# Transposed keys copied by VectorE, a late exponential, fewer small sums and another order of TensorE's work around an attention stage

## The chip, the cores and the metric

The kernel runs on the 8 cores of one Trainium2 chip, with the same program on each; no core talks to another. The metric is the device time of one execution in microseconds, taken from the slowest core.

## The reference

The input x has 2 batches of 1024 tokens of width 128. Each `norm` is a layer normalisation over the width, without weights. `ffn` is a mixture of 4 experts (128 to 512 to 128) with the top two of the router's logits; `attn` is attention of a batch with itself, in which small probabilities are cut out and come back only as their sum:

```
def attn(x, W):                                   # x: (2, 1024, 128)
    probs = softmax(x @ x.T / sqrt(128))          # 1024 x 1024 per batch
    small = probs < 0.01
    vac   = where(small, probs, 0).sum(-1)        # one number per row
    keep  = where(small, 0, probs)
    keep  = keep / (keep.sum(-1) + 1e-9)
    return keep @ x + 0.01 * (vac broadcast over the width) @ W.T

x = x + 0.5 * ffn(norm(x))
x = x + attn(norm(x), W)
x = x + 0.5 * ffn(norm(x))
```

## The kernel before

**What a core does.** Each core owns 256 of a batch's 1024 tokens, in two row tiles of 128, and gives out only those. The first feed-forward layer and its normalisation are computed by each core for all 1024 tokens (8 tiles), because all are keys of its attention. Then come attention for its two row tiles (`q` is 0 or 1) and the second feed-forward layer for the same two tiles. The file is one program with a part for each engine; the order on an engine is the order of the text, and semaphores are waited for in between. Nothing is planned by the machine: the order around the change is written out by hand.

**Keys in three parts.** `PARTS` splits the 8 key tiles into part 0 (tiles 0 to 3, keys 0 to 511), part 1 (tiles 4 and 5) and part 2, called `END` (tiles 6 and 7). The parts become ready one after the other, as the first feed-forward layer ends. For each part `normed_T` (L548) transposes the normalised tiles `aN` on TensorE into PSUM, `aT_copy` (L767, ScalarE) copies them to `aT`, and `scores(c, q)` (L562) multiplies the row tile q with part c. `exp(c, q)` (L771, ScalarE) takes the exponentials with their row sums. ScalarE's order is L821 to L835: a table load, the copy of part 0, the normalisation of part 1 (L759, two tiles), exp(0,0), the copy of part 1, exp(0,1), the copy of END, exp(1,0), exp(END,0), exp(1,1), exp(END,1), then the five copies of kept scores.

**The end of the first feed-forward layer.** Tiles 4 to 7 are finished by rows: `rows_down(u, tiles)` (L443) multiplies the hidden units u with the down weights for the named tiles, and VectorE adds the result with its gate into X (`residual_by_rows`, L1087). The last two units, `END_UNITS`, give tiles 6 (t = 0) and 7 (t = 1). TensorE's order before (L633 to L648): both units for t = 0, the transpositions of part 0, both units for t = 1, the wide scores (0,0) and (0,1), the transpositions of part 1, a row sum of W (L535), the transpositions of END, then the scores (1,0), (END,0), (1,1), (END,1), then `WARM_FOR_MASK` matmuls on a tile of zeros (`keep_warm`, L590).

**Masks and sums.** On VectorE, `early_sum` (L1137) adds the row sums of parts 0 and 1, `threshold` (L1143) adds that of END and multiplies by 0.01. `keep(q, i)` (L1150) sets every exponential below the threshold to zero and sums the rest, piece by piece: row tile 0 has three pieces (256, 256 and 512 keys), row tile 1 two of 512. `full_sum` (L1157) makes the sum and its reciprocal, `kept_sums` (L1164) the sum of the kept, the vacuum's share and the reciprocal of the denominator. `attention_vacuum` (L1178) adds the vacuum's part to X, `attention_out` (L1184) the attended part. Each mask is transposed piece by piece (`kept_T`, L571), copied by ScalarE (`keptT_copy`, L776) and multiplied with the keys (`attend`, L579).

**Behind attention.** `own_norm_start` (L1191) begins the last normalisation of a row tile; POOL makes the reciprocal root (L875), VectorE normalises (L927), TensorE transposes (`x_T(OWN_PART)`, L492), VectorE copies the first tile (L933), and the matmuls of the second feed-forward layer begin with `own_ups` (L416). The transposition stands inside the last attention matmuls: TensorE's queue has `attend(1, 1)` up to the last key tile, `x_T(OWN_PART)`, then the last key tile (L658 to L660).

Of the kernel before, what the change touches and what calls it, by code (L numbers as in the profile page):

```python
# [7 lines left out]
ALU = mybir.AluOpType  # L8
# [3 lines left out]
P = 128  # L12
# [8 lines left out]
OT = 2  # L21
# [13 lines left out]
def build(nc, data, out):  # L35

    E, H, D, NT = 4, 4 * P, P, 8
    HT = H // P
    K = E * HT
    N = NT * P  # L40
# [52 lines left out]
    ADDS_OF_FIRST = 4  # L93


    WARM_FOR_MASK, WARM_FOR_COPY = 5, 2

    OWN_EARLY = 3
    OWN_AHEAD = 2
# [26 lines left out]
    with ExitStack() as ctx:  # L126
        def sb(name, shape, dt=F32):
            return ctx.enter_context(nc.sbuf_tensor(name, shape, dt))
# [27 lines left out]
        before = sb("before", [P, E, E])  # L156
        neg_mean_rstd = sb("neg_mean_rstd", [P, OT])
        c_exp, c_sum, y_shift = sb("c_exp", [P, E]), sb("c_sum", [P, 1]), sb("y_shift", [P, E])
        w_sum_all = sb("w_sum_all", [P, D])
        warm = sb("warm", [P, GW], F32R)  # L160
        table_warm, exp_warm = sb("table_warm", [P, 1]), sb("exp_warm", [P, 1])

# [6 lines left out]
        class Norm:  # L169
# [30 lines left out]
        expS, kept = sb("expS", [P, OT, N]), sb("kept", [P, OT, N])  # L200
        keptT = sb("keptT", [P, OT, N])
        Z_part, kept_part = sb("Z_part", [P, OT, NPART]), sb("kept_part", [P, OT, NPART])
        Z_early, Z, Z_thresh, kept_sum, inv_Z, vac, vac_share, den, inv_den = (
            sb(n, [P, OT]) for n in ("Z_early", "Z", "Z_thresh", "kept_sum", "inv_Z", "vac", "vac_share", "den", "inv_den"))

        h_ps = ctx.enter_context(nc.psum_tensor("h_ps", [P, NBUF, GW], F32))
        y_ps = ctx.enter_context(nc.psum_tensor("y_ps", [P, YBUF, GW], F32))
# [39 lines left out]
        def keys(c):  # L247

            return slice(PARTS[c][0] * P, (PARTS[c][0] + PARTS[c][1]) * P)
# [53 lines left out]
        def aT_ps_of(c):  # L303

            return (prep_ps[:], y_ps[:, 0, :], y_ps[:, 1, :])[c][:, 0:PARTS[c][1] * P]
# [12 lines left out]
            return bank[:, 0:PARTS[c][1] * P]  # L318

        SCORE_ORDER = [(0, q) for q in range(OT)] + [(c, q) for q in range(OT) for c in range(1, NPART)]  # L320
        EXP_ORDER = [(0, 0), (0, 1), (1, 0), (END, 0), (1, 1), (END, 1)]

        def scored(c, q):

# [61 lines left out]
        def _(pe):  # L386
# [56 lines left out]
            def rows_down(u, tiles):  # L443

                _, _, ks, _, n, share = UNITS[u]
                for t in tiles:
                    for i, k in enumerate(ks):
                        last = mm(rows_ps(share, t), h_full[:, u % NBUF, i * n + t * P:i * n + (t + 1) * P], w2_raw[:, k, :],  # L448
                                  start=(k % HT == 0 and (t == 0 or share in (LAST_ROW_SHARE, LAST_SHARE))),
                                  stop=(k % HT == HT - 1 and (t == n // P - 1 or share in (LAST_ROW_SHARE, LAST_SHARE))))  # L450
                    if u == len(UNITS) - 1 and t < OT - 1:
                        last.then_inc(own_rows_ps, 1)
                    if u == END_UNITS[-1] and t < OT - 1:
                        last.then_inc(end_rows_ps, 1)
                if OT - 1 in tiles:
                    last.then_inc(h_used, 1)
# [122 lines left out]
            def attend(q, i, *part):  # L579
                first, end = part or PIECES[q][i]  # L580
                if first == PIECES[q][i][0]:
                    pe.wait_ge(keptT_done, piece_count(q, i))
                if i == 0:
                    pe.wait_ge(*((w_sum_done, 1) if q == 0 else (exp_done, OT * NPART)))
                for at in range(first, end, P):
                    last = mm(att_ps(q), keptT[:, q, at:at + P], aN[:, at // P, :], start=(at == 0), stop=(at + P == N))  # L586
                if end == N:
                    last.then_inc(att_ps_done, 1)
# [43 lines left out]

            rows_bank_free(LAST_ROW_SHARE)  # L633
            pe.wait_ge(h_gelu, FFN1_UNITS)
            for u in END_UNITS:
                rows_down(u, range(OT - 1))
            normed_T(0)
            for u in END_UNITS:
                rows_down(u, range(OT - 1, OT))
            for c, q in SCORE_ORDER[:OT]:  # L640
                scores(c, q)
            normed_T(1)
# [12 lines left out]
            attend(0, 2)  # L655
            kept_T(1, 1)
            attend(1, 0)
            attend(1, 1, N // 2, N - P)  # L658
            x_T(OWN_PART)
            attend(1, 1, N - P, N)  # L660

            own_ups(0)
            rows_bank_free(OWN_SHARE)
# [22 lines left out]
        def _(act):  # L686
            def copy(dst, src):
                return nc.scalar.activation(dst, src, ACT.Copy)  # L688
# [75 lines left out]
                    nc.scalar.activation(aN[:, t, :], X[:, t, :], ACT.Identity, bias=neg_mean_rstd[:, t - first:t - first + 1],  # L764
                                         scale=att_norm.rstd[:, t:t + 1]).then_inc(part1_done, 1)

            def aT_copy(c):  # L767
                act.wait_ge(aT_ps, c + 1)
                copy(aT[:, keys(c)], aT_ps_of(c)).then_inc(aT_done, 1)

            def exp(c, q):  # L771
                act.wait_ge(score_ps, scored(c, q))
                nc.scalar.activation(expS[:, q, keys(c)], scores_at(c, q), ACT.Exp, scale=SCALE,  # L773
                                     accum_out=Z_part[:, q, c:c + 1]).then_inc(exp_done, 1)

            def keptT_copy(q, i):  # L776
                act.wait_ge(keptT_ps, piece_count(q, i))
                first, end = PIECES[q][i]
                copy(keptT[:, q, first:end], piece_ps(q, i)).then_inc(keptT_done, 1)
# [39 lines left out]
                    copy(shift_all[:].rearrange("p e d -> p (e d)"), prep_ps[:]).then_inc(shift_done, 1)  # L819

            load_exp_table()  # L821
            aT_copy(0)
            normalise_part1()
            exp(0, 0)
            aT_copy(1)
            exp(0, 1)
            aT_copy(END)
            exp(1, 0)
            exp(END, 0)
            exp(1, 1)  # L830
            exp(END, 1)
            for q in range(OT):
                for i in range(len(PIECES[q])):
                    keptT_copy(q, i)
            load_gelu_table()  # L835
            for u in range(OWN_AHEAD):
                early_gelu(FFN1_UNITS + u, 0)
# [76 lines left out]
        def _(dve):  # L914
# [12 lines left out]
            def normalise(norm, dst, part, first, n):  # L927
                dve.wait_ge(norm.rstd_done, part)
                for t in range(first, first + n):
                    ve.tensor_scalar(dst[:, t, :], X[:, t, :], norm.mean_var[:, t, 0:1], norm.rstd[:, t:t + 1],  # L930
                                     ALU.subtract, ALU.mult).then_inc(norm.y_done, 1)
# [200 lines left out]

            def W_row_sum_copy():
                dve.wait_ge(w_sum_ps, 1)
                ve.tensor_scalar(w_sum_all[:], y_ps[:, 2, 0:D], 0.01, None, ALU.mult).then_inc(w_sum_done, 1)

            def early_sum(q):  # L1137

                dve.wait_ge(exp_done, exp_count(END - 1, q))
                ve.tensor_tensor(Z_early[:, q:q + 1], Z_part[:, q, 0:1], Z_part[:, q, 1:2],  # L1140
                                 ALU.add).then_inc(z_early_done, 1)
# [22 lines left out]
            def kept_sums(q):  # L1164

                one = slice(q, q + 1)
                dve.wait_ge(kept_done, piece_count(q, len(PIECES[q]) - 1))
                ve.tensor_reduce(kept_sum[:, one], kept_part[:, q, 0:len(PIECES[q])], AX.X, ALU.add).then_inc(att_small[q], 1)
                dve.wait_ge(att_small[q], 3)
                ve.tensor_tensor(vac[:, one], Z[:, one], kept_sum[:, one], ALU.subtract).then_inc(att_small[q], 1)  # L1170
                ve.scalar_tensor_tensor(out=den[:, one], in0=Z[:, one], scalar=SUM_EPS, in1=kept_sum[:, one],
                                        op0=ALU.mult, op1=ALU.add).then_inc(att_small[q], 1)
                dve.wait_ge(att_small[q], 4)
                ve.tensor_tensor(vac_share[:, one], vac[:, one], inv_Z[:, one], ALU.mult).then_inc(att_small[q], 1)
                dve.wait_ge(att_small[q], 5)
                ve.reciprocal(inv_den[:, one], den[:, one]).then_inc(att_small[q], 1)

            def attention_vacuum(q):  # L1178
                dve.wait_ge(w_sum_done, 1)
                dve.wait_ge(att_small[q], 6)  # L1180
                ve.scalar_tensor_tensor(out=X[:, q, :], in0=w_sum_all[:], scalar=vac_share[:, q:q + 1], in1=X[:, q, :],
                                        op0=ALU.mult, op1=ALU.add).then_inc(att_vac, 1)

            def attention_out(q):  # L1184
                dve.wait_ge(att_vac, q + 1)
                dve.wait_ge(att_small[q], 7)
                dve.wait_ge(att_ps_done, q + 1)
                ve.scalar_tensor_tensor(out=X[:, q, :], in0=att_ps(q), scalar=inv_den[:, q:q + 1], in1=X[:, q, :],
                                        op0=ALU.mult, op1=ALU.add).then_inc(att_out, 1)
# [102 lines left out]
            norm_var(att_norm, end_tile + 1, 1, end_tile + 1)  # L1292
            for c in range(2, len(ATT_NORMS)):
                normalise(att_norm, aN, c + 1, *ATT_NORMS[c])
            W_row_sum_copy()
            early_sum(0)

            threshold(0)
            keep(0, 0)
            keep(0, 1)  # L1300
            early_sum(1)
            keep(0, 2)
            threshold(1)
            full_sum(0)
            keep(1, 0)
            kept_sums(0)
            attention_vacuum(0)
            keep(1, 1)
            full_sum(1)
            attention_out(0)  # L1310
            own_norm_start(0)
            kept_sums(1)
            normalise(ffn_norm, ffn_normed, OWN_PART + 1, 0, 1)
            attention_vacuum(1)
# [61 lines left out]
```

## Time and profile before

| what | value |
|---|---|
| median of 3 runs | 91.46 us (91.03 to 91.62) |
| the profiled execution | 92.05 us |
| its span, slowest core (core 5) | 90.3 us |
| spans of the other cores | 88.5 to 89.3 us |
| mean granted TensorE clock, core 5 | 1.000 |
| TensorE (PE) busy | 84.5 us, 94% |
| VectorE (DVE) busy | 65.9 us, 73% |
| ScalarE (ACT) busy | 58.8 us, 65% |
| GpSimd (POOL) busy | 20.6 us, 23% |

The times are of the device; the span runs from the first to the last instruction of the core and is shorter than the execution's time by what lies around it. PE is TensorE's matmul, PEld its weight load, which overlaps PE. A transposition of one tile is one matmul, an fp32 product is two passes (two matmul instructions), so that `x8` for L448 is four products. Ends of matmuls are modelled. A value in square brackets behind a row is the idle time of the engine ahead of it and what ended that.

### The profile page before, as it was taken

How to read it: one execution, taken by the hardware profiler on the slowest of the kernel's cores; microseconds unless marked ns; L12 is line 12 of the kernel's file. 1: busy time of each engine (PE TensorE's matmuls, PEld its weight loads, DVE VectorE, ACT ScalarE, POOL GpSimd, SP SyncE). 2: the span in 40 equal slices, each digit the busy share in tenths (PEclk: the TensorE clock that was granted, in tenths of full speed). 3: DMA queues.
4: the chain of work that ended last, by engine and by line, in shares of the span. 5: the costliest groups of instructions: out<-in, count | busy, mean ns of one | idle time of the engine just before them, and what ended most of it. 6: DMA issues, size and time to landing. Idle time of an engine off the chain costs nothing.

```text
span 90.3 us, 1511 instructions; the slowest of 8 cores (88.5 to 90.3 us)
## 1 busy us (share of the span) xinstructions
PE 84.5 (94%) x498; PEld 71.8 (80%) x498; DVE 65.9 (73%) x225; ACT 58.8 (65%) x127; POOL 20.6 (23%) x33
## 2 busy tenths in 40 slices
PE   3999769999999999999999999999999999999990
PEld 3769568866878887877888899995679979999980
DVE  2375057979999898799998978998289871894241
ACT  0733299886979769696868664846875557839210
POOL 5060054280000068583241002207000201000000
PEclk9999999999999999999999999999999999999999
DMA  0979670004720004720000000000000000000001
GB/s 10 269 182 239 193 267 37 0 1 61 305 116 4 0 0 65 305 102 0 0 0 7 0 0 0 0 0 0 0 0 11 0 0 0 0 7 0 0 0 58
DMA packets 2719, 5.05 MB, mean 56 GB/s; under 512 B 536, under 2 KB 1432, under 8 KB 2456
## 3 DMA queue, kind: packets, MB, share of 16 engines
q1 hardware_dynamic: 2136, 4.56, 17.6%
q10 hardware_dynamic: 576, 0.41, 1.5%
q8 instruction: 4, 0.07, 0.3%
q14 instruction: 3, 0.02, 0.1%
HBM read 4.80 MB, written 0.16 MB: 55 GB/s over the span
## 4 chain that ended last, share of the span: by engine, by line
PE 74%; DMA 11%; DVE 7%; ACT 3%; SPq 1%; issue 1%
DMA w_raw<-data 11%; PE h_ps L413 9%; PE h_ps L407 8%; PE h_ps L410 8%; PE y_ps L448 8%; PE y_ps L487 7%; PE y_ps L489 6%; PE y_ps L488 6%; PE y_ps L484 4%; PE h_ps L427 3%; PE y_ps L586 2%; PE h_ps L576 2%; PE prep_ps L586 2%; DVE X L1108 2%; ACT expS L773 1%; DVE aN L930 1%
## 5 line engine op out<-in xcount | busy, mean ns | idle before, releaser
L1046 DVE TENSOR_TENSOR h_lo<-h_ps,h_hi 128x512 fp32r<-128x512 f32 x24 | 16.4, 684 | 2.2 <-ACT h_ps L711 1.9
L707 ACT ACTIVATE h_hi<-h_ps,w_in_sb 128x512 fp32r<-128x512 f32 x19 | 13.1, 691 | 6.0 <-PE h_ps L413 5.6
L711 ACT ACTIVATE h_ps<-h_ps,w_in_sb 128x512 f32<-128x512 f32 x24 | 15.8, 659 | 0.8 <-PE h_ps L413 0.8
L407 PE MATMUL h_ps<-xT_hi,w_hi 128*128 128x512 f32 (+1 forms) x40 | 14.8, 371 | 0.0
L413 PE MATMUL h_ps<-xT_lo,w_hi 128*128 128x512 f32 (+1 forms) x40 | 14.3, 356 | 0.0
L711 ACT ACTIVATE h_full<-h_ps,w_in_sb 128x256 f32<-128x256 f32 x26 | 10.5, 474 | 5.4 <-PE h_ps L413 5.4
L410 PE MATMUL h_ps<-xT_hi,w_lo 128*128 128x512 f32 (+1 forms) x40 | 13.9, 348 | 0.0
L448 PE MATMUL y_ps<-w_raw,h_full 128*128 128x128 f32 x88 | 11.0, 276 | 0.0
L448 PEld LDWEIGHTS y_ps<-w_raw,h_full 128*128 128x128 f32 x88 | 10.4, 192 | 0.1
L487 PE MATMUL y_ps<-h_hi,w_lo 128*128 128x512 f32 x24 | 9.9, 412 | 0.2 <-issue 0.2
L489 PE MATMUL y_ps<-h_hi,w_hi 128*128 128x512 f32 x24 | 9.5, 395 | 0.0
L488 PE MATMUL y_ps<-h_lo,w_hi 128*128 128x512 f32 x24 | 9.5, 395 | 0.0
L413 PEld LDWEIGHTS h_ps<-xT_lo,w_hi 128*128 128x128 f32 x40 | 7.5, 188 | 1.8 <-DVE xT_lo L951 0.7
L407 PEld LDWEIGHTS h_ps<-xT_hi,w_hi 128*128 128x128 f32 x40 | 7.5, 188 | 1.6 <-ACT xT_hi L688 0.4
L410 PEld LDWEIGHTS h_ps<-xT_hi,w_lo 128*128 128x128 f32 x40 | 7.5, 188 | 1.2
L860 POOL TENSOR_TENSOR w_lo<-w_in_sb,w_hi 128x512 fp32r<-128x512 f32 x3 | 3.9, 1285 | 18.5 <-DVE y_sum L1060 12.5
L878 POOL TENSOR_TENSOR ffn_rstd<-ffn_mean_var,neg_half 128x2 f32<-128x2 f32 (+2 forms) x5 | 3.7, 734 | 15.0 <-DVE ffn_mean_var L924 15.0
L598 PE MATMUL h_ps<-warm 128*128 128x512 f32 x13 | 5.3, 577 | 1.5 <-DVE warm L1197 1.5
L1108 DVE SCALAR_TENSOR_TENSOR X<-y_ps,row_gates,X 128x128 f32<-128x128 f32 x11 | 3.4, 344 | 4.0 <-PE y_ps L448 3.8
L865 POOL TENSOR_TENSOR w_lo<-w_raw,w_hi 128x512 fp32r<-128x512 f32 x4 | 5.1, 1290 | 2.9 <-DVE ffn_normed L930 2.5
L878 POOL TENSOR_TENSOR att_rstd<-att_mean_var,neg_half 128x1 f32<-128x1 f32 (+2 forms) x4 | 2.8, 705 | 12.3 <-DVE att_mean_var L924 12.3
L487 PEld LDWEIGHTS y_ps<-h_hi,w_lo 128*128 128x128 f32 x24 | 4.5, 188 | 1.3 <-issue 0.6
(159 smaller groups left out, 166.9 us busy)
## 6 DMA issues: line engine op xcount, KB each, us to landing
gate_all<-gate_dram SPq DMA_DIRECT2D x2, 1024.0 KB, 5.2
w_raw<-data SPq DMA_DIRECT2D x4, 256.0 KB, 10.3
w_in_sb<-data SPq DMA_DIRECT2D x3, 256.0 KB, 10.5
X<-data SPq DMA_DIRECT2D x2, 128.0 KB, 3.1
X<-data SPq DMA_DIRECT2D x1, 256.0 KB, 10.0
w_in_sb<-data ACTq DMA_DIRECT2D x1, 136.0 KB, 3.6
w_in_sb<-data ACTq DMA_DIRECT2D x1, 128.0 KB, 3.1
const_in<-data ACTq DMA_DIRECT2D x1, 70.0 KB, 9.7
```

The source lines that it names most:

```text
L407: mm(ps, hi, hi_x, start=True, stop=False)
L410: mm(ps, lo, hi_x, start=False, stop=False)
L413: last = mm(ps, hi, lo_x, start=False, stop=True)
L448: last = mm(rows_ps(share, t), h_full[:, u % NBUF, i * n + t * P:i * n + (t + 1) * P], w2_raw[:, k, :], start=(k % HT == 0 and (t == 0 or ...
L487: mm(ps, w2_lo[:, k, :], hi, start=start, stop=False)
L488: mm(ps, w2_hi[:, k, :], lo, start=False, stop=False)
L489: last = mm(ps, w2_hi[:, k, :], hi, start=False, stop=stop)
L598: mm(h_ps[:, NBUF - 1, :], warm[:, 0:P], warm[:], start=True, stop=True)
L707: nc.scalar.activation(h_hi[:, b, cols], h_ps[:, b, cols], ACT.Gelu, bias=b1_col[:, k:k + 1])
L711: last = nc.scalar.activation(full[:, b, cols], h_ps[:, b, cols], ACT.Gelu, bias=b1_col[:, k:k + 1])
L878: gp.tensor_tensor(norm.rstd[:, t], norm.mean_var[:, t, 1], neg_half[:, t], ALU.pow).then_inc(norm.rstd_done, 1)
L1046: ve.tensor_tensor(h_lo[:, b, :], h_ps[:, b, :], h_hi[:, b, :], ALU.subtract).then_inc(h_lo_done, 1)
```

## The change

- TensorE multiplies the last two units for both tiles first, tile by tile, and only then transposes the keys of part 0.
- The copies of transposed keys 4 to 7 (parts 1 and END) are made by VectorE, ahead of the copy of W's row sum. The copy of part 0 stays on ScalarE.
- ScalarE makes the first copy of kept scores ahead of its last exponential, exp(END,1). The list of exponentials is now the list of scores; both hold the same six entries in the same order.
- The vacuum's share is made in one VectorE instruction instead of two, with the opposite sign, and the row sum of W is scaled by -0.01 instead of 0.01.
- On VectorE, the third mask of row tile 0 stands ahead of the early sum of row tile 1, the full sum of row tile 0 behind the first mask of row tile 1, and the full sum of row tile 1 behind the start of the first own normalisation.
- `WARM_FOR_MASK` is 2 instead of 5.
- The first own transposition stands ahead of the last two key tiles of `attend(1, 1)` instead of the last one.

```diff
-    WARM_FOR_MASK, WARM_FOR_COPY = 5, 2
+    WARM_FOR_MASK, WARM_FOR_COPY = 2, 2
...
-        EXP_ORDER = [(0, 0), (0, 1), (1, 0), (END, 0), (1, 1), (END, 1)]
+        EXP_ORDER = SCORE_ORDER
...
             pe.wait_ge(h_gelu, FFN1_UNITS)
-            for u in END_UNITS:
-                rows_down(u, range(OT - 1))
+            for t in range(OT):
+                for u in END_UNITS:
+                    rows_down(u, range(t, t + 1))
             normed_T(0)
-            for u in END_UNITS:
-                rows_down(u, range(OT - 1, OT))
             for c, q in SCORE_ORDER[:OT]:
                 scores(c, q)
...
-            attend(1, 1, N // 2, N - P)
+            attend(1, 1, N // 2, N - OT * P)
             x_T(OWN_PART)
-            attend(1, 1, N - P, N)
+            attend(1, 1, N - OT * P, N)
...
-            aT_copy(0)
+            first_aT_copy()
             normalise_part1()
-            exp(0, 0)
-            aT_copy(1)
-            exp(0, 1)
-            aT_copy(END)
-            exp(1, 0)
-            exp(END, 0)
-            exp(1, 1)
+            for c, q in EXP_ORDER[:-1]:
+                exp(c, q)
+            keptT_copy(0, 0)
             exp(END, 1)
-            for q in range(OT):
-                for i in range(len(PIECES[q])):
-                    keptT_copy(q, i)
+            keptT_copy(0, 1)
+            keptT_copy(0, 2)
+            for i in range(len(PIECES[1])):
+                keptT_copy(1, i)
...
+            def aT_copy(c):
+                dve.wait_ge(aT_ps, c + 1)
+                ve.tensor_copy(aT[:, keys(c)], aT_ps_of(c)).then_inc(aT_done, 1)
...
                 dve.wait_ge(att_small[q], 3)
-                ve.tensor_tensor(vac[:, one], Z[:, one], kept_sum[:, one], ALU.subtract).then_inc(att_small[q], 1)
+                ve.tensor_scalar(neg_vac_share[:, one], kept_sum[:, one], inv_Z[:, one], 1.0, ALU.mult,
+                                 ALU.subtract).then_inc(att_small[q], 1)
                 ve.scalar_tensor_tensor(out=den[:, one], in0=Z[:, one], scalar=SUM_EPS, in1=kept_sum[:, one],
                                         op0=ALU.mult, op1=ALU.add).then_inc(att_small[q], 1)
-                dve.wait_ge(att_small[q], 4)
-                ve.tensor_tensor(vac_share[:, one], vac[:, one], inv_Z[:, one], ALU.mult).then_inc(att_small[q], 1)
...
+            aT_copy(1)
+            aT_copy(END)
             W_row_sum_copy()
             early_sum(0)
 
             threshold(0)
             keep(0, 0)
             keep(0, 1)
+            keep(0, 2)
             early_sum(1)
-            keep(0, 2)
             threshold(1)
+            keep(1, 0)
             full_sum(0)
-            keep(1, 0)
             kept_sums(0)
             attention_vacuum(0)
             keep(1, 1)
-            full_sum(1)
             attention_out(0)
             own_norm_start(0)
+            full_sum(1)
             kept_sums(1)
```

## Rows read from the trace of the kernel before

**Rows 1.** The profile page: busy time of each engine; the chain by engine.

```profile
PE 84.5 (94%) x498; PEld 71.8 (80%) x498; DVE 65.9 (73%) x225; ACT 58.8 (65%) x127; POOL 20.6 (23%) x33
...
PE 74%; DMA 11%; DVE 7%; ACT 3%; SPq 1%; issue 1%
```

**Rows 2.** Chain that ended last, 61 to 65 us: start, length, what.

```profile
61.75 0.88 ACT aN L764 x2
62.63 0.57 ACT expS L773 x2
...
64.19 0.28 ACT aT L688
...
64.51 0.70 PE y_ps L569 x2
```

**Rows 3.** Timeline of TensorE, 59.7 to 66 us: start, length, what.

```profile
59.70 0.60 PE L559 MATMUL prep_ps<-ident,aN 128*128 128x128 f32 x4
60.13 1.06 PE L448 MATMUL h_ps<-w_raw,h_full 128*128 128x128 f32 x8
...
61.03 1.94 PE L569 MATMUL h_ps<-aT 128*128 128x512 f32 x4
...
62.80 0.38 PE L559 MATMUL y_ps<-ident,aN 128*128 128x128 f32 x2
...
63.25 0.38 PE L559 MATMUL y_ps<-ident,aN 128*128 128x128 f32 x2
...
65.72 0.94 PE L593 MATMUL y_ps<-warm 128*128 128x256 f32 x5
```

**Rows 4.** Timeline of ScalarE, 60 to 68 us.

```profile
60.33 0.60 ACT L688 ACTIVATE aT<-prep_ps 128x512 f32<-128x512 f32 x1 [1.20 <-PE prep_ps L559]
...
62.54 0.57 ACT L773 ACTIVATE expS<-h_ps 128x512 f32<-128x512 f32 x1
...
64.07 0.39 ACT L688 ACTIVATE aT<-y_ps 128x256 f32<-128x256 f32 x1
...
65.25 0.38 ACT L773 ACTIVATE expS<-y_ps 128x256 f32<-128x256 f32 x1 [0.38 <-PE y_ps L569]
...
67.10 0.79 ACT L688 ACTIVATE keptT<-h_ps 128x256 f32<-128x256 f32 x2 [0.52 <-PE h_ps L576]
```

**Rows 5.** Timeline of VectorE, 61 to 71 us.

```profile
61.23 0.35 DVE L1108 SCALAR_TENSOR_TENSOR X<-h_ps,row_gates,X 128x128 f32<-128x128 f32 x1
...
65.83 0.21 DVE L1146 TENSOR_SCALAR Z_thresh<-Z_part,Z_early 128x1 f32<-128x1 f32 x1 [0.77 <-ACT expS L773]
...
66.08 0.48 DVE L1153 SCALAR_TENSOR_TENSOR kept<-expS,Z_thresh 128x256 f32<-128x256 f32 x1
...
67.64 0.21 DVE L1146 TENSOR_SCALAR Z_thresh<-Z_part,Z_early 128x1 f32<-128x1 f32 x1
...
68.03 0.73 DVE L1153 SCALAR_TENSOR_TENSOR kept<-expS,Z_thresh 128x512 f32<-128x512 f32 x1
...
69.60 0.75 DVE L1153 SCALAR_TENSOR_TENSOR kept<-expS,Z_thresh 128x512 f32<-128x512 f32 x1
...
70.67 0.35 DVE L1188 SCALAR_TENSOR_TENSOR X<-y_ps,inv_den,X 128x128 f32<-128x128 f32 x1
```

**Rows 6.** Timeline of TensorE at 72.6 us, the first own transposition.

```profile
72.65 0.33 PE L500 MATMUL y_ps<-ident,ffn_normed 128*128 128x128 f32 x1
```

**Rows 7.** Groups by line and shape: count, busy us, mean ns, idle before.

```profile
L1044 DVE CAST h_hi<-h_ps 128x512 fp32r<-128x512 f32 x5 | 3.4, 683 | 0.1
...
L951 DVE TENSOR_TENSOR xT_lo<-y_ps,xT_hi 128x256 fp32r<-128x256 f32 x1 | 0.4, 425 | 1.0 <-ACT xT_hi L688 1.0
...
L1162 DVE RECIPROCAL inv_Z<-Z 128x1 f32<-128x1 f32 x2 | 0.3, 164 | 0.1
...
L688 ACT ACTIVATE aT<-y_ps 128x256 f32<-128x256 f32 x2 | 0.8, 386 | 0.0
```

**Rows 8.** Stretch 9 to 12 us: start:end, length, busy per engine, granted clock, DMA.

```profile
9.00:12.00 3.00, 1.66 (x13) 1.29 (x12) 0.45 (x3) 1.21 (x4) 0.12 (x1) 1.00 0.71 231
```

More of the change, by code:

```diff
@@ L158, in build @@
         c_exp, c_sum, y_shift = sb("c_exp", [P, E]), sb("c_sum", [P, 1]), sb("y_shift", [P, E])
-        w_sum_all = sb("w_sum_all", [P, D])
+        neg_w_sum = sb("neg_w_sum", [P, D])
         warm = sb("warm", [P, GW], F32R)
@@ L202, in build @@
         Z_part, kept_part = sb("Z_part", [P, OT, NPART]), sb("kept_part", [P, OT, NPART])
-        Z_early, Z, Z_thresh, kept_sum, inv_Z, vac, vac_share, den, inv_den = (
-            sb(n, [P, OT]) for n in ("Z_early", "Z", "Z_thresh", "kept_sum", "inv_Z", "vac", "vac_share", "den", "inv_den"))
+        Z_early, Z, Z_thresh, kept_sum, inv_Z, neg_vac_share, den, inv_den = (
+            sb(n, [P, OT]) for n in ("Z_early", "Z", "Z_thresh", "kept_sum", "inv_Z", "neg_vac_share", "den", "inv_den"))
         h_ps = ctx.enter_context(nc.psum_tensor("h_ps", [P, NBUF, GW], F32))
@@ L765, in normalise_part1, with first_aT_copy @@
                                          scale=att_norm.rstd[:, t:t + 1]).then_inc(part1_done, 1)
-            def aT_copy(c):
-                act.wait_ge(aT_ps, c + 1)
-                copy(aT[:, keys(c)], aT_ps_of(c)).then_inc(aT_done, 1)
+            def first_aT_copy():
+                act.wait_ge(aT_ps, 1)
+                copy(aT[:, keys(0)], aT_ps_of(0)).then_inc(aT_done, 1)
             def exp(c, q):
@@ L1134, in W_row_sum_copy @@
                 dve.wait_ge(w_sum_ps, 1)
-                ve.tensor_scalar(w_sum_all[:], y_ps[:, 2, 0:D], 0.01, None, ALU.mult).then_inc(w_sum_done, 1)
+                ve.tensor_scalar(neg_w_sum[:], y_ps[:, 2, 0:D], -0.01, None, ALU.mult).then_inc(w_sum_done, 1)
+            def aT_copy(c):
+                dve.wait_ge(aT_ps, c + 1)
+                ve.tensor_copy(aT[:, keys(c)], aT_ps_of(c)).then_inc(aT_done, 1)
             def early_sum(q):
@@ L1179, in attention_vacuum @@
                 dve.wait_ge(w_sum_done, 1)
-                dve.wait_ge(att_small[q], 6)
-                ve.scalar_tensor_tensor(out=X[:, q, :], in0=w_sum_all[:], scalar=vac_share[:, q:q + 1], in1=X[:, q, :],
+                dve.wait_ge(att_small[q], 4)
+                ve.scalar_tensor_tensor(out=X[:, q, :], in0=neg_w_sum[:], scalar=neg_vac_share[:, q:q + 1], in1=X[:, q, :],
                                         op0=ALU.mult, op1=ALU.add).then_inc(att_vac, 1)
@@ L1185, in attention_out @@
                 dve.wait_ge(att_vac, q + 1)
-                dve.wait_ge(att_small[q], 7)
+                dve.wait_ge(att_small[q], 6)
                 dve.wait_ge(att_ps_done, q + 1)
```

## Prediction

> **What bounds the kernel now.** I read the page first: TensorE is busy 94% of the span and 74% of the chain that ended last lies on it [rows 1]. That is an average. The change touches only the attention stage, from 59 to 73 us, so the chain there decides. In it the work leaves TensorE: the chain runs over ScalarE's normalisation (61.75), its exponentials (62.63), its copy of the last transposed keys (64.19), and only then back to TensorE's scores (64.51) [rows 2]. The reader is to see that between 61 and 64.5 us ScalarE is the bound: it copies keys and takes exponentials in one queue. Then I read TensorE's own timeline [rows 3]: it goes without a gap from the transpositions of keys 0 to 3 (59.70) over the down matmuls of the last key tile (60.13) to the wide scores (61.03). ScalarE's copy of those keys, 60.33 to 60.93, lies wholly behind the down matmuls [rows 4]. Later VectorE's masks set the pace, from the first threshold at 65.83 to the first attention addition at 70.67 [rows 5], and the first own transposition follows at 72.65 [rows 6].
>
> **The order of the down matmuls.** They now stand ahead of the four transpositions. They take 60.13 to 61.03, 0.90 us [rows 3]. So they run 59.70 to 60.60, the transpositions start at 60.60 instead of 59.70, the copy starts 0.63 later as now (59.70 to 60.33) and ends at 61.83, and the scores start 0.10 behind its end as now, at 61.93 instead of 61.03 [rows 3, 4]. What hid the copy is gone: TensorE has nothing between 61.0 and 61.9. The gain is small: VectorE's addition for that tile at 61.23 [rows 5] started at most 0.04 behind the last matmul that it needs (the eight end at 60.13 + 1.06 = 61.19), and other VectorE work stands in front of it. I take 0.
>
> Who pays? The four score passes start 0.43 us apart at their rate ((62.80 - 61.03) / 4 = 0.44); the last ends at 62.97, so the first row tile's scores are whole at about 62.1, and its exponential started at 62.54, behind the normalisation: 0.45 of the 0.90 is slack. TensorE's queue has no such slack: the transpositions of keys 4 and 5 stood right behind the scores at 62.80, those of keys 6 and 7 at 63.25 [rows 3]. They go to 63.70 and 64.15.
>
> **Copies on VectorE.** ScalarE loses two copies of 0.386 us; VectorE, which only waits here until its first threshold, makes them at its rate for 128x256 out of PSUM, 0.425 us [rows 7] (that row subtracts one operand from another; a plain copy may be quicker, so I keep 0.386 to 0.425 as bounds and take 0.425, which is of VectorE). The gain is not the duration: the last keys' copy stood behind the second exponential until 64.07 though its transpositions were ready at 63.25 + 0.38 + 0.04 = 63.67 [rows 3, 4]. Now it need not wait, but its transpositions come 0.90 later: ready at 64.57, copied at 65.00. From the end of that copy to the exponential that closes row tile 0 it is 0.79 now (64.46 to 65.25 [rows 4]), so that starts at 65.79, **0.54 later**. The threshold follows 0.58 behind it (65.83 [rows 5]): 66.37. In one formula: 0.90 of delay less 0.37 from the earlier copy. The first transposed copy stays on ScalarE, and the order of the exponentials is the same six as before, whatever its new name; 0 for that.
>
> The row for 128x512 says the same of the port: VectorE takes 683 ns [rows 7] for a rounding copy out of PSUM. The Trainium skill, page "VectorE: DVE Perf Modes", section "Why PSUM operands drop a tier", says that an fp32 operand in PSUM allows no fast mode, which speaks against moving these copies to VectorE. By the table in that page's section "The TRN2 errata" a 128x256 copy would be 0.39 us, an estimate; the sum would then be 0.03 lower, and by the rule alone the move would be a small loss instead of a gain.
>
> **Warm-up matmuls, 5 to 2.** They start at 65.72 and the five have some 0.12 each [rows 3], while the first mask is ready only at 66.08 + 0.48 = 66.56 [rows 5]. They lay behind the mask: 0 to 0.05 gained, I take 0; what they may have been for is the third rival.
>
> **The last exponential behind the first copy of kept scores.** From here I count from the first mask (66.08 now, 66.62 then). ScalarE's first copy of kept scores starts 1.02 behind it and is half of 0.79 [rows 4], so it ends at 1.42; the last exponential follows, and its threshold 0.58 later, at 2.00. Now that threshold stood at 67.64, or 1.56 [rows 5]. The mask behind it came 0.39 later because the full sum stood between; now 0.25 (65.83 to 66.08): 2.25 instead of 1.95, **0.30 late**.
>
> **Small sums.** Between the first and the second mask of row tile 1 lie 1.57 us (68.03 to 69.60 [rows 5]). The full sum of row tile 0, two dependent instructions of 0.16 [rows 7], joins them; of the five others one goes, but it lay beside the denominator's reciprocal. Bounds: +0.16 and +0.35; I take +0.27. So the second mask starts at 3.52 + 0.30 + 0.27 = 4.09 instead of 3.52. The first attention addition stood at 70.67, or 4.59, with the second tile's full sum in front. That sum moves behind the normalisation's statistics, so the addition can follow the mask after 0.67, at 4.76. TensorE's last attention matmuls for it, also put off by the late mask, end at 4.58 by the same steps and do not decide. Of 0.57 lateness **0.17** is left. The sums that moved then fill the time in which POOL makes the reciprocal root; VectorE is done as POOL is. The first own transposition goes from 6.57 to 6.74.
>
> **Two key tiles instead of one behind that transposition.** Two more passes of some 0.11 stand behind it. They lie beside VectorE's copy of the transposed rows, but the second row tile's attention addition waits for them: it ends up about 0.24 late. The end follows the later of the two, so I take 0.2.
>
> **Sum:** 0.54 + 0.2 = 0.74, say **+0.75 us**. Everything behind shifts with it: no DMA is issued or moved, SP and POOL keep their order. The profiled execution took 92.05 us (span 90.3 and 1.75 around it) and would take 92.8. It stands 0.6 above the median of the runs, 91.46; on that scale the forecast is **92.2 us**, 0.8% slower.
>
> **Rivals.**
> *The order of the down matmuls costs nothing* (the other side). Place: TensorE between 59.7 and 61.9. If the scores are no later than now, the early copy leaves -0.37, and with +0.2 behind it the time is 91.46 - 0.17 = 91.3. The point from which it decides: scores at most 0.17 later. For it: the exponential has 0.45 of slack. Against it: TensorE has no gap there to take up 0.90, and the transpositions behind the scores have no slack. Below 91.3 it goes only if the late masks cost nothing either: 91.1.
>
> *The late exponential is not covered.* If TensorE's queue, waiting for the mask of row tile 1 ahead of the last attention matmuls of tile 0, passes the 0.57 on in full, it is 0.54 + 0.57 = 1.1, or 92.6. For it: those matmuls stand behind that mask in TensorE's queue. Against it: by the sum they end before VectorE is free.
>
> *The clock falls.* The change opens a gap of 0.9 us in TensorE's work and takes three warm-up matmuls away. In the trace the granted clock stays 1.00, the level of 2.4 GHz, over 9 to 12 us, where TensorE was without work for 1.34 of 3 us [rows 8]; that speaks against it. If the other level (1.2 GHz) were granted in the masks' stage, the 16 transpositions and 16 attention matmuls of two passes, 48 passes of some 0.11, would take up to twice as long; a third of them costs 1.8, so 94.0. The Trainium skill, page "TensorE: Matmul & The Clock Gate", Part 1, has the half rate as the default and activity as what releases it; by that rule this rival would come true if the gaps are enough, and no row here shows such a fall.
>
> **How the numbers follow.** Chances: forecast 0.62 (its own range 91.8 to 92.6, from the bounds of the small sums, the copies and the cover), order free 0.17, exponential uncovered 0.14, clock 0.07. The range reaches from 91.1, the lower end of the order that costs nothing, to 92.9, above the uncovered exponential; the clock's case and the tails stay out, 0.18. A measurement of this kernel can tell about 1%: below 90.55 is faster, above 92.37 slower. Slower: 0.18 of the forecast's 0.62, 0.13 of the uncovered case, 0.07 of the clock: 0.38. Faster: 0.06, of the first rival. Same: 0.56.
>
> **What would show it.** In the profile after: a gap of some 0.9 us on TensorE ahead of the wide scores with the copy of keys 0 to 3 as releaser; the first exponential waiting for scores, not for the normalisation; the first threshold some 0.5 later behind the last down matmuls than now; the second threshold about 2.0 behind the first mask; the first attention addition right behind a mask. I am wrong if the wide scores start less than 0.5 later, if VectorE's copies take over 0.6, if the first own transposition stands within 6.6 of the first mask, or if the clock is below 1.00 in this stage.

## The result and the profile after

The changed kernel took 92.13 us in the median of 17 runs (91.81 to 92.94), the kernel before 91.41 us (90.99 to 94.31). The ratio is 1.0088, 95% interval 1.0065 to 1.0111: slower by 0.9%. The forecast was +0.75 us, or 92.2 us; measured is +0.72. One run of the kernel before, at 94.31, fell into a slower state that executions of several kernels here show; the ratios leave such runs out. By the prediction's own marks (slower above 92.37) this outcome is "same", to which it gave 0.56.

The two profiled spans say nothing of this: 90.3 us before, 90.0 after. The chain of before holds a wait for weights from memory, 11% of the span; the chain of after holds none. The median core does tell: in these two executions it took 88.9 us on either die before and 89.7 after. The attention stage has to be compared from a point of its own. I take the moment at which TensorE has finished tile 6's down matmuls and goes on: to the transpositions of part 0 before (59.70, [rows 3]), to tile 7's down matmuls after (58.68). Times "behind the start" count from there.

The page after, busy time and chain by engine, to be held against [rows 1]:

```profile
PE 84.7 (94%) x495; PEld 72.1 (80%) x495; DVE 66.4 (74%) x225; ACT 58.0 (64%) x125; POOL 20.6 (23%) x33
...
PE 88%; DVE 5%; ACT 3%; issue 1%; DVEq 0%
```

The busy times hardly moved; the chain's share of TensorE did, from 74 to 88%, but mostly because the wait for weights is not in it. The averages don't show the change. The chain does (start, length, what; it answers to [rows 2]):

```profile
59.74 0.45 PE prep_ps L559 x4
...
60.21 0.61 ACT aT L687
...
60.86 1.98 PE h_ps L569 x4
62.84 0.23 PE y_ps L559 x2
...
63.10 0.44 DVE aT L1137
...
64.31 0.93 ACT expS L772 x4
...
65.34 0.23 DVE Z_thresh L1148
```

Before, this stretch ran through ScalarE's normalisation, exponentials and copy of keys. Now it goes TensorE, ScalarE's copy of part 0 (60.21), wide scores (60.86), transpositions (62.84), VectorE's copy (63.10), scores, exponentials (64.31). The copy that the down matmuls used to hide is a link of the chain. TensorE's timeline, against [rows 3] and [rows 6]; the last row is the second `own_ups`:

```profile
58.68 1.06 PE L448 MATMUL h_ps<-w_raw,h_full 128*128 128x128 f32 x8
...
60.86 1.98 PE L569 MATMUL h_ps<-aT 128*128 128x512 f32 x4 [0.69 <-ACT aT L687]
...
62.68 0.38 PE L559 MATMUL y_ps<-ident,aN 128*128 128x128 f32 x2
...
63.12 0.38 PE L559 MATMUL y_ps<-ident,aN 128*128 128x128 f32 x2
...
72.23 0.33 PE L500 MATMUL y_ps<-ident,ffn_normed 128*128 128x128 f32 x1
...
76.27 1.58 PE L427 MATMUL h_ps<-own_xT,w_in_sb 128*128 128x128 f32 x12
```

The wide scores start 2.18 behind the start of the stage (60.86 - 58.68); before it was 61.03 - 59.70 = 1.33. TensorE's bracket behind them, 0.69 us idle until ScalarE's copy of `aT`, shows where the time goes (the forecast gap of 0.9 counted the transpositions by the spacing of their starts, the bracket counts from their modelled end at 59.57 + 0.60), and the transpositions follow 0.90 and 0.89 later than before. ScalarE's rows, against [rows 4]:

```profile
60.21 0.60 ACT L687 ACTIVATE aT<-prep_ps 128x512 f32<-128x512 f32 x1 [2.09 <-PE prep_ps L559]
...
62.02 0.60 ACT L772 ACTIVATE expS<-h_ps 128x512 f32<-128x512 f32 x1 [0.44 <-PE h_ps L569]
...
64.76 0.38 ACT L772 ACTIVATE expS<-y_ps 128x256 f32<-128x256 f32 x1
...
66.61 0.38 ACT L687 ACTIVATE keptT<-h_ps 128x256 f32<-128x256 f32 x1 [0.95 <-PE h_ps L576]
...
66.89 0.38 ACT L772 ACTIVATE expS<-prep_ps 128x256 f32<-128x256 f32 x1
```

The first exponential now waits 0.44 for the scores. The one that closes row tile 0 starts 6.08 behind the start, before 5.55: +0.53. VectorE, against [rows 5]:

```profile
63.10 0.87 DVE L1137 COPY aT<-y_ps 128x256 f32<-128x256 f32 x2 [0.96 <-PE y_ps L559]
...
65.34 0.21 DVE L1148 TENSOR_SCALAR Z_thresh<-Z_part,Z_early 128x1 f32<-128x1 f32 x1 [0.35 <-ACT expS L772]
...
65.59 0.49 DVE L1155 SCALAR_TENSOR_TENSOR kept<-expS,Z_thresh 128x256 f32<-128x256 f32 x1
...
67.47 0.21 DVE L1148 TENSOR_SCALAR Z_thresh<-Z_part,Z_early 128x1 f32<-128x1 f32 x1 [0.24 <-ACT expS L772]
...
67.72 0.75 DVE L1155 SCALAR_TENSOR_TENSOR kept<-expS,Z_thresh 128x512 f32<-128x512 f32 x1
...
69.50 0.74 DVE L1155 SCALAR_TENSOR_TENSOR kept<-expS,Z_thresh 128x512 f32<-128x512 f32 x1
...
70.22 0.35 DVE L1189 SCALAR_TENSOR_TENSOR X<-y_ps,inv_den,X 128x128 f32<-128x128 f32 x1
...
71.85 0.33 DVE L926 TENSOR_SCALAR ffn_normed<-X,ffn_mean_var,ffn_rstd 128x128 f32<-128x128 f32 x1
...
73.14 0.35 DVE L1189 SCALAR_TENSOR_TENSOR X<-prep_ps,inv_den,X 128x128 f32<-128x128 f32 x1 [0.25 <-PE prep_ps L586]
```

The first mask is at 6.91 behind the start, before 6.38: **+0.53**. From that mask on, the second threshold comes at 1.88 (before 1.56), the two masks of row tile 1 at 2.13 and 3.91 (before 1.95 and 3.52), the first attention addition at 4.63 (before 4.59), the first own transposition at 6.64 (before 6.57). Of the late mask nearly nothing is left there; the transposition, at 72.23, follows VectorE's normalised rows (71.85 + 0.33 = 72.18). But the second attention addition, 73.14, waits 0.25 for TensorE and stands at 7.55. Two rows of before for the end of the stage:

```profile
73.34 0.35 DVE L1188 SCALAR_TENSOR_TENSOR X<-prep_ps,inv_den,X 128x128 f32<-128x128 f32 x1
...
76.51 1.58 PE L427 MATMUL h_ps<-own_xT,w_in_sb 128*128 128x128 f32 x12
```

Its second addition stood at 7.26 behind the mask, and the second `own_ups` at 10.43; after, 76.27 - 65.59 = 10.68: **+0.25**. Together 0.78 us in the stage, for 0.72 in the medians. Cores 0 and 3 of both executions give the same lengths to 0.02. The clock, in the stretch with the gap (columns as in [rows 8]):

```profile
60.00:61.00 1.00, 0.31 (x3) 0.14 (x2) 0.97 (x6) 0.79 (x2) 0.79 (x2) 1.00 0.00 0
```

TensorE worked 0.31 of that microsecond and the granted clock stayed at 1.00, the level of 2.4 GHz, as in all the rest of the stage.

### The profile page after: what moved, and what is told of

Read it like the earlier page. It is cut to its first block, busy times and chain, and to the rows that moved or that the text cites. A ratio compares the mean times of both kernels' runs of the same rounds, so it can differ in the third digit from the quotient of the medians.

```text
span 90.0 us, 1503 instructions; the slowest of 8 cores (89.2 to 90.0 us)
## 1 busy us (share of the span) xinstructions
PE 84.7 (94%) x495; PEld 72.1 (80%) x495; DVE 66.4 (74%) x225; ACT 58.0 (64%) x125; POOL 20.6 (23%) x33
## 4 chain that ended last, share of the span: by engine, by line
PE 88%; DVE 5%; ACT 3%; issue 1%; DVEq 0%
PE y_ps L448 11%; PE h_ps L413 10%; PE h_ps L407 10%; PE h_ps L410 10%; PE y_ps L487 7%; PE h_ps L598 7%; PE y_ps L489 6%; PE y_ps L488 6%; PE y_ps L484 4%; PE h_ps L427 3%; PE h_ps L569 3%; DVE kept L1155 2%; PE prep_ps L586 2%; ACT expS L772 1%; PE prep_ps L513 1%
## 5 line engine op out<-in xcount | busy, mean ns | idle before, releaser
L598 PE MATMUL h_ps<-warm 128*128 128x512 f32 x13 | 6.2, 651 | 1.5 <-DVE warm L1198 1.5
L598 PEld LDWEIGHTS h_ps<-warm 128*128 128x128 f32 x13 | 4.0, 328 | 2.3 <-DVE warm L1198 1.5
```

The source lines that it names most:

```text
L598: mm(h_ps[:, NBUF - 1, :], warm[:, 0:P], warm[:], start=True, stop=True)
```

## The experiments

Two lengths tell the kernels apart: from the start of the stage to the first mask, and from there to the second `own_ups`. Each is the difference of two starts in the timeline of that kernel's slowest core. Ratios are to the kernel before, run on the same chip.

| kernel | to first mask | mask to second own_ups | sum against before | ratio, 95% interval |
|---|---|---|---|---|
| before | 6.38 | 10.43 | | |
| changed | 6.91 | 10.68 | +0.78 | 1.0088 (1.0065 to 1.0111) |
| 1 changed, old order of down matmuls | 6.01 | 10.69 | -0.11 | 0.9985 (0.9959 to 1.0011) |
| 2 before, new order of down matmuls | 7.26 | 10.43 | +0.88 | 1.0080 (1.0053 to 1.0107) |
| 3 before, copies on VectorE | 6.01 | 10.43 | -0.37 | 0.9942 (0.9917 to 0.9967) |
| 4 changed, last exponential early | 6.91 | 10.65 | +0.75 | 1.0081 (1.0053 to 1.0108) |
| 5 changed, one key tile behind the transposition | 6.90 | 10.63 | +0.72 | 1.0062 (1.0037 to 1.0086) |
| 6 changed, 5 warm-up matmuls | 6.91 | 10.69 | +0.79 | 1.0070 (1.0043 to 1.0097) |
| 7 changed, edits of 1, 4 and 5 undone | 6.01 | 10.46 | -0.34 | 0.9952 (0.9930 to 0.9974) |
| 8 before, two key tiles behind the transposition | 6.38 | 10.62 | +0.19 | 1.0032 (1.0013 to 1.0052) |
| 9 as 7, full sum ahead of the mask | 6.01 | 10.46 | -0.34 | 0.9977 (0.9949 to 1.0005) |
| 10 changed, half of tile 7's matmuls behind the transpositions | 6.46 | 10.68 | +0.33 | 1.0031 (1.0010 to 1.0052) |

**1. The changed kernel with the old order.**

```diff
-            for t in range(OT):
-                for u in END_UNITS:
-                    rows_down(u, range(t, t + 1))
+            for u in END_UNITS:
+                rows_down(u, range(OT - 1))
             normed_T(0)
+            for u in END_UNITS:
+                rows_down(u, range(OT - 1, OT))
```

> The changed kernel with the old order of the down matmuls (tile 6, transpositions of part 0, tile 7). Theory (the order is the loss): the wide scores start right behind the down matmuls again, the first threshold comes 0.9 us earlier, so 91.2 us, ratio to the kernel before 0.998. Rival (the order is free, the late masks and sums make the loss): no move, 92.1 us, ratio 1.008.

Timeline of this kernel: start of the stage, wide scores, first mask.

```profile
58.61 0.60 PE L559 MATMUL prep_ps<-ident,aN 128*128 128x128 f32 x4
...
59.94 1.94 PE L569 MATMUL h_ps<-aT 128*128 128x512 f32 x4
...
64.62 0.48 DVE L1156 SCALAR_TENSOR_TENSOR kept<-expS,Z_thresh 128x256 f32<-128x256 f32 x1
```

The scores are back at 1.33 with no idle time ahead of them, and the mask at 6.01, 0.90 earlier than in the changed kernel. 0.9985 as expected; the rival, 1.008, lies outside the interval. The order of the down matmuls costs 0.90, more than the whole loss; what is left of the change, 0.37 gained ahead of the mask and 0.26 lost behind it, nearly cancels.

**2. The kernel before with the new order alone.** The edit is that of experiment 1 backwards.

> The kernel before with nothing but the new order of the down matmuls. Theory: the whole 0.85 of late scores meets ScalarE's queue of copies and exponentials, in which the copy of keys 4 and 5 now also waits; the exponential that closes row tile 0 comes 1.0 us later, so 92.4 us, ratio 1.011. Rival (the order is free): 91.4 us, ratio 1.000. A third reading, that ScalarE's slack of 0.45 takes up half of it: +0.45, ratio 1.005.

Timeline: start of the stage, ScalarE's copy of keys 4 and 5, first mask.

```profile
58.69 1.06 PE L448 MATMUL h_ps<-w_raw,h_full 128*128 128x128 f32 x8
...
63.10 0.38 ACT L687 ACTIVATE aT<-y_ps 128x256 f32<-128x256 f32 x1 [0.39 <-PE y_ps L559]
...
65.95 0.48 DVE L1152 SCALAR_TENSOR_TENSOR kept<-expS,Z_thresh 128x256 f32<-128x256 f32 x1
```

The copy sits between two exponentials and waits 0.39 for TensorE. The mask came 0.88 later, less than the 1.0 worked out, and neither none nor 0.45: ScalarE's slack of 0.45 at the first exponential did not help, since TensorE's queue passed its lateness on. The ratio, 1.0080, has both 1.011 and the third reading's 1.005 just outside its interval; the size was too high, the direction is settled.

**3. The kernel before with the copies on VectorE alone.** `aT_copy(1)` and `aT_copy(END)` leave ScalarE's list and stand on VectorE ahead of `W_row_sum_copy()`, as in the change.

```diff
             exp(0, 0)
-            aT_copy(1)
             exp(0, 1)
-            aT_copy(END)
             exp(1, 0)
...
+            aT_copy_on_vector(1)
+            aT_copy_on_vector(END)
             W_row_sum_copy()
```

> The kernel before with nothing but the copies of transposed keys 4 to 7 moved to VectorE. Theory: the last keys are copied as soon as they are transposed, the exponential that closes row tile 0 comes 0.37 us earlier and nothing behind it is later, so 91.05 us, ratio 0.996. Rival (VectorE reads PSUM slower than ScalarE and the chain does not gain): 91.4 to 91.5 us, ratio 1.000 to 1.001.

Timeline: start of the stage, both copies, first mask.

```profile
58.62 0.60 PE L559 MATMUL prep_ps<-ident,aN 128*128 128x128 f32 x4
...
62.15 0.87 DVE L1137 COPY aT<-y_ps 128x256 f32<-128x256 f32 x2
...
64.63 0.48 DVE L1155 SCALAR_TENSOR_TENSOR kept<-expS,Z_thresh 128x256 f32<-128x256 f32 x1
```

The mask is 0.37 earlier, to the hundredth what the sum gave, and nothing behind it moved. 0.9942, a little below the expected 0.996, which the interval holds: this part alone makes the kernel faster than before.

**4. The changed kernel with the last exponential early again.**

```diff
-            for c, q in EXP_ORDER[:-1]:
+            for c, q in EXP_ORDER:
                 exp(c, q)
-            keptT_copy(0, 0)
-            exp(END, 1)
-            keptT_copy(0, 1)
-            keptT_copy(0, 2)
+            for i in range(len(PIECES[0])):
+                keptT_copy(0, i)
```

> The changed kernel with the last exponential back ahead of the first copy of kept scores. Theory (its lateness is covered by TensorE's queue and by VectorE): the second threshold comes 0.2 us earlier behind the first mask, of which some 0.1 us reaches the end, so 92.0 us, ratio 1.007. Rival (the lateness is not covered): 0.2 to 0.5 us gained, 91.6 to 91.9 us, ratio 1.002 to 1.005.

Timeline: first mask, first own transposition, second attention addition.

```profile
66.15 0.48 DVE L1153 SCALAR_TENSOR_TENSOR kept<-expS,Z_thresh 128x256 f32<-128x256 f32 x1
...
72.76 0.33 PE L500 MATMUL y_ps<-ident,ffn_normed 128*128 128x128 f32 x1
...
73.67 0.35 DVE L1187 SCALAR_TENSOR_TENSOR X<-prep_ps,inv_den,X 128x128 f32<-128x128 f32 x1 [0.25 <-PE prep_ps L586]
```

The transposition comes at 6.61 instead of 6.64, the addition at 7.52 instead of 7.55, still waiting 0.25 for TensorE. The second threshold came 0.20 earlier (1.68 behind the mask), and next to nothing of it reached the end; in this kernel, with its two key tiles behind the transposition, the late exponential is covered.

**5. The changed kernel with one key tile behind the transposition.**

```diff
-            attend(1, 1, N // 2, N - OT * P)
+            attend(1, 1, N // 2, N - P)
             x_T(OWN_PART)
-            attend(1, 1, N - OT * P, N)
+            attend(1, 1, N - P, N)
```

> The changed kernel with the first own transposition back ahead of only the last key tile. Theory (the two key tiles behind the transposition put off the second row tile's attention addition): the stretch from the first mask to the second own up matmuls shrinks from 10.7 us to 10.4 to 10.5, so 91.9 us, ratio 1.006. Rival (the late exponential and the order of the sums make that loss): the stretch stays at 10.7, ratio 1.008 to 1.009.

Timeline: first mask, attention matmuls of row tile 1, VectorE's normalised rows, first own transposition, second attention addition.

```profile
66.37 0.48 DVE L1155 SCALAR_TENSOR_TENSOR kept<-expS,Z_thresh 128x256 f32<-128x256 f32 x1
...
71.58 1.78 PE L586 MATMUL prep_ps<-aN,keptT 128*128 128x128 f32 x14
...
72.62 0.33 DVE L926 TENSOR_SCALAR ffn_normed<-X,ffn_mean_var,ffn_rstd 128x128 f32<-128x128 f32 x1
...
73.20 0.27 PE L500 MATMUL y_ps<-ident,ffn_normed 128*128 128x128 f32 x1
...
73.84 0.35 DVE L1189 SCALAR_TENSOR_TENSOR X<-prep_ps,inv_den,X 128x128 f32<-128x128 f32 x1
```

The addition no longer waits (7.47), but the transposition itself is late: 6.83 instead of 6.64. Its rows were ready at 72.95, 0.25 before it started: TensorE's attention matmuls, put off by the late mask, now run right up to it. The stretch shrank by 0.05, not by the 0.2 to 0.3 that the theory wanted: this expectation failed, though the ratio, 1.0062, is the one that it named (the interval, up to 1.0086, holds the changed kernel's too). The rival's 10.7 is nearer, but its cause, the late exponential and the order of the sums, is not the whole one: the two key tiles by themselves cost 0.19 (experiment 8).

**6. The changed kernel with 5 warm-up matmuls.** One constant, `WARM_FOR_MASK`, from 2 to 5.

> The changed kernel with 5 warm-up matmuls ahead of the first mask's transposition again. Theory (they lie behind the mask): no move, ratio 1.008 to 1.009, the same granted clock of 1.00 and the first mask's transposition at 0.55 us behind the mask's start as now. Rivals: they delay the transposition, +0.3 us, ratio 1.012; or the clock needs them, then the changed kernel itself would show a clock below 1.00 in this stage and this run would be faster.

Timeline: warm-up matmuls, first mask, its transposition.

```profile
65.25 0.94 PE L593 MATMUL y_ps<-warm 128*128 128x256 f32 x5
...
65.61 0.49 DVE L1155 SCALAR_TENSOR_TENSOR kept<-expS,Z_thresh 128x256 f32<-128x256 f32 x1
...
66.16 0.85 PE L576 MATMUL h_ps<-ident,kept 128*128 128x128 f32 x4
```

The transposition stands 0.55 behind the mask, as in the changed kernel, and both lengths agree to 0.01; the clock is 1.00 in both. The ratio, 1.0070, is a little below the expected 1.008 to 1.009, which lie within its interval. The three matmuls cost and bring nothing here.

**7. Three edits undone.** The edits of 1, 4 and 5 together.

> The changed kernel with three of its edits undone: the old order of the down matmuls, the last exponential ahead of the copies of kept scores, the own transposition ahead of one key tile. The copies on VectorE, the fewer small sums and their order stay. Theory (only the copies gain): first threshold 0.37 us earlier than in the kernel before, the rest as long as there, 90.9 us by this theory's sum of 91.13 - 0.37 = 90.8, ratio 0.994 to 0.996. Rival (the new order of the sums gains by itself): below 0.992.

The mask is at 6.01 and the rest takes 10.46, against 10.43 before; 0.9952. What separates this from experiment 3, the new order of the sums, one sum fewer and three warm-up matmuls fewer, brings nothing that shows.

**8. The kernel before with two key tiles behind the transposition.** The edit of experiment 5 backwards.

> The kernel before with nothing but the own transposition ahead of the last two key tiles. Theory: the first own transposition is no earlier (it waits for VectorE's normalised rows), the second row tile's attention addition is 0.2 us later, the stretch from the first mask to the second own up matmuls goes from 10.4 to 10.6, ratio 1.002. Rival (the transposition starts earlier and the end gains): stretch 10.3 or less, ratio 0.998.

Timeline: first mask, first own transposition, second attention addition.

```profile
65.09 0.48 DVE L1153 SCALAR_TENSOR_TENSOR kept<-expS,Z_thresh 128x256 f32<-128x256 f32 x1
...
71.66 0.33 PE L500 MATMUL y_ps<-ident,ffn_normed 128*128 128x128 f32 x1 [0.19 <-DVE ffn_normed L930]
...
72.58 0.35 DVE L1188 SCALAR_TENSOR_TENSOR X<-prep_ps,inv_den,X 128x128 f32<-128x128 f32 x1 [0.25 <-PE prep_ps L586]
```

The transposition waits for VectorE's normalised rows and is no earlier (6.57 in both); the addition waits 0.25 for TensorE and goes from 7.26 to 7.49. The stretch is 0.19 longer, as expected, and the ratio agrees.

**9. As 7, with the full sum of row tile 0 ahead of the first mask of row tile 1.**

```diff
             threshold(1)
+            full_sum(0)
             keep(1, 0)
-            full_sum(0)
             kept_sums(0)
```

> The previous version (old order of the down matmuls, early last exponential, transposition ahead of one key tile, copies on VectorE) with the full sum of row tile 0 put back ahead of the first mask of row tile 1. Theory (behind the first mask TensorE's queue is the bound, so VectorE's small sums are free): second mask of row tile 1 some 0.2 us earlier, first attention addition still 4.6 us behind the first mask, stretch from the first mask to the second own up matmuls 10.4 to 10.5, ratio 0.994 to 0.996. Rival (the masks are the bound): stretch 10.2, ratio 0.992.

Timeline: first mask, first attention addition.

```profile
64.94 0.48 DVE L1154 SCALAR_TENSOR_TENSOR kept<-expS,Z_thresh 128x256 f32<-128x256 f32 x1
...
69.53 0.35 DVE L1188 SCALAR_TENSOR_TENSOR X<-y_ps,inv_den,X 128x128 f32<-128x128 f32 x1 [0.26 <-PE y_ps L586]
```

The addition stands at 4.59, as before, now with 0.26 of idle time that TensorE's attention matmuls ended. The second mask of row tile 1 came 0.13 earlier than in experiment 7 (3.58 against 3.71), not 0.2, and the stage is as long to the hundredth: with the exponential early, the place of this sum is free. With the late exponential it was not tried. The measured ratio, 0.9977, is above the expected 0.994 to 0.996, with an interval that holds 0.995; since the stage is the same, I take nothing from the difference.

**10. Half of tile 7's matmuls behind the transpositions.**

```diff
-            for t in range(OT):
-                for u in END_UNITS:
-                    rows_down(u, range(t, t + 1))
+            for u in END_UNITS:
+                rows_down(u, range(OT - 1))
+            rows_down(END_UNITS[0], range(OT - 1, OT))
             normed_T(0)
+            rows_down(END_UNITS[1], range(OT - 1, OT))
```

> The changed kernel with half of tile 7's down matmuls (one of the two units, 0.45 us) behind the transpositions of part 0. Theory (the time from the transpositions to the scores is what counts, and every 0.1 us of it shows): the wide scores start 0.40 instead of 0.85 later than with the old order, the first mask comes 0.4 to 0.45 us earlier than in the changed kernel, 6.45 to 6.5 behind the start of the stage, 91.4 to 91.5 us at the 91.14 of the kernel before, ratio 1.003 to 1.004. Rival (only the full cover helps, or ScalarE's slack takes the first 0.45): ratio 1.008 as the changed kernel, or 0.9985 as with the whole old order.

Timeline: start of the stage (tile 7's first unit), wide scores, first mask.

```profile
59.17 0.61 PE L448 MATMUL h_ps<-w_raw,h_full 128*128 128x128 f32 x4
...
60.90 1.98 PE L569 MATMUL h_ps<-aT 128*128 128x512 f32 x4 [0.24 <-ACT aT L688]
...
65.63 0.48 DVE L1156 SCALAR_TENSOR_TENSOR kept<-expS,Z_thresh 128x256 f32<-128x256 f32 x1
```

The scores start at 1.73, 0.45 earlier than in the changed kernel and 0.40 later than with the old order, with 0.24 idle instead of 0.69. The mask follows at 6.46, the ratio at 1.0031. Neither rival fits: with 0, 0.40 and 0.85 of lateness at the scores the mask stands at 6.01, 6.46 and 6.91. At these three points it follows the scores, with 0.05 on top once TensorE stands waiting.

## Why the prediction came out as it did

**The order of the down matmuls** was the step that carried the forecast, and it was right in mechanism and nearly in size: the scores 0.85 late instead of 0.90 (the copy's end and the scores lie 0.05 apart, not 0.10, when TensorE stands waiting). The scores then took 0.05 longer, so that the transpositions were 0.90 late after all; that these two small misses cancel is luck. The 0.90 reached the first mask (0.90 in experiment 1, 0.88 in experiment 2). Experiments 1, 2 and 10 show it from three sides. The rival that the order is free fell with them.

**Copies on VectorE:** 0.87 us for two, 425 ns each, the value taken from the nearest row of VectorE. The estimate from the Trainium skill, page "VectorE: DVE Perf Modes", section "The TRN2 errata", 0.39 us, is 8% too low here, and the measurement decides. The Trainium skill's rule in the section "Why PSUM operands drop a tier" of that page, that an fp32 operand in PSUM allows no fast mode, agrees with the 425 ns. Yet the move pays, because the place in the queue counted and not the duration: the last keys no longer wait behind the second exponential. Experiment 3 gives -0.37, the number of the sum.

**First mask:** +0.54 forecast, +0.53 measured.

**The last exponential** was mis-sized: 0.30 late forecast for the first mask of row tile 1, 0.18 measured. ScalarE starts the exponential 0.28 behind the start of the copy (66.61 to 66.89), not at its end, which the forecast put 0.40 behind that start; the two instructions overlap by 0.10 us (66.61 + 0.38 against 66.89).

**Small sums:** 0.27 forecast, 0.21 measured (the masks of row tile 1 stand 1.78 apart, before 1.57). The first attention addition came 0.04 late instead of 0.17, the first own transposition 0.07 instead of 0.17; at 6.64 it lies only 0.04 beyond the 6.6 that would have counted against the forecast. What was said not to decide, TensorE's last attention matmuls for the addition, did not: it stands right behind the mask.

**The two key tiles** were said to put the second addition off by 0.24, and the end to follow the later of it and the first own transposition. The addition was 0.29 late and the end 0.25, where 0.2 was taken, but the rows show another rule. The key tiles stand behind the transposition in TensorE's queue, so its lateness and their two passes add. The addition is 0.23 late behind a transposition that is on time (experiment 8), 0.26 behind one that is 0.04 late (experiment 4) and 0.29 behind one that is 0.07 late. With the 0.17 that the prediction had for the transposition, about 0.22 on top would have made 0.39 at the addition and, by an estimate from these rows, some 0.35 at the end (0.04 below the addition, as in all three) and 0.9 in total. So the size of this term is partly luck: a transposition forecast too late, and a lateness that was not passed on, made up for each other.

What I had not seen either is how this edit and the late exponential hang together. The step treated the cover of the exponential as given by VectorE and TensorE; experiment 5 shows that the early transposition is itself part of that cover. Undoing one alone returned 0.03 or 0.05 (experiments 4 and 5), undoing both, with the old order in place, 0.23 (10.69 in experiment 1 against 10.46 in experiment 7). Each alone costs nearly the whole 0.2: the two key tiles by the second addition (experiment 8), the late mask by the first transposition (experiment 5).

**The clock:** the gap of 0.7 us and the fewer warm-up matmuls left it at 1.00. The Trainium skill's "TensorE: Matmul & The Clock Gate", Part 1, says that activity releases the full rate; the trace agrees as far as it goes, with 1.00 through a gap of this size, as did [rows 8] before. No profiled stage here shows a fall.

What stays open: why the medians of experiments 7 and 9 differ by 0.37 us on equal stages. The spans of all cores narrow it down: in the median of the runs the middle core took 88.65 us in experiment 7 and 88.6 in experiment 9, the slowest 88.9 and 89.3. So the difference lies in the slowest core of a run and not in all cores; what holds that core up no experiment here shows.

## What to carry to other kernels

When a queue of matmuls is reordered, look for the copy that the moved matmuls were hiding: the matmuls cost the same wherever they stand, but the copy behind them becomes part of the chain, here 0.9 us for the matmuls moved, in proportion. Moving a copy to an idle engine can pay though that engine is slower at it, if the copy stood in a queue behind work that it does not need. Edits that each seem free may draw on the same slack, so that undoing either alone returns nothing; undo them singly and together before one is called harmless. And work that stands behind a late instruction in the same queue adds to its lateness: the later of two delays counts only where the two run side by side.

## What the runs showed of the hardware that was not expected

Scores that start from a standing TensorE need slightly longer than in a running queue: the four wide passes took 1.98 us behind a wait (the changed kernel) and 1.94 us right behind other matmuls (experiment 1). Since these ends are modelled, the starts count more: to the next transposition it is 1.82 us behind a wait (60.86 to 62.68) and 1.77 without one (61.03 to 62.80 [rows 3]). The instruction that makes the vacuum's share with two scalars takes 214 ns where each of the two that it replaced took 160: one instruction fewer saved 0.11 us of busy time instead of 0.16.
